# Another placing of TensorE's work over the slots of a batch, with the bond chunks one behind their damage chunks

## The diff under test

The bond chunks of a group of four are taken in other slots: none in the first, one behind in the second and third, and two in the fourth. The order of ScalarE's Gelus and of TensorE's contractions follows this. The tables get other slots: a hidden layer's block stands whole in one slot instead of in two halves, and the maximum, the exponential, the value rows, the transposes, the bands, the output projection and the projections move. Some of the PSUM banks are exchanged, three waits of TensorE are dropped, one now names another bank use, and the load of x for the first residual stands between the band reads instead of at the head of the iteration.

```diff
--- before.py
+++ after.py
@@ -44,7 +44,7 @@
 
 def bonds_of(k):
 
-    return (k,)
+    return ((), (k - 1,), (k - 1,), (k - 1, k))[k % 4]
 
 
 ACT_ORDER = [c for k in range(NCH) for c in [(DMG, k)] + [(BOND, j) for j in bonds_of(k)]]
@@ -59,43 +59,40 @@
 STEP = NSLOT
 V1, V2, V3, V4 = NSLOT, 2 * NSLOT, 3 * NSLOT, 4 * NSLOT
 PE_MLP = {
-    "yT": V2 + 13, "gate0": V2 + 15, "up0": V2 + 15, "gate1": V2 + 17, "up1": V2 + 17, "gate2": V2 + 19,
-    "up2": V2 + 19, "gate3": V2 + 21, "up3": V2 + 21, "h1_0": V2 + 23, "h1_1": V2 + 25, "h1_2": V2 + 28,
-    "h1_3": V2 + 30, "h2_0": V3 + 1, "h2_1": V3 + 3, "h2_2": V3 + 5, "h2_3": V3 + 7, "mlpout": V3 + 9,
+    "yT": V2 + 18, "gate0": V2 + 19, "up0": V2 + 19, "gate1": V2 + 21, "up1": V2 + 21, "gate2": V2 + 23,
+    "up2": V2 + 23, "gate3": V2 + 25, "up3": V2 + 25, "h1_0": V2 + 27, "h1_1": V2 + 29, "h1_2": V2 + 31,
+    "h1_3": V3 + 1, "h2_0": V3 + 3, "h2_1": V3 + 5, "h2_2": V3 + 7, "h2_3": V3 + 9, "mlpout": V3 + 11,
 }
-PE_MLP_SECOND = {
-    "h1_0": V2 + 24, "h1_1": V2 + 26, "h1_2": V2 + 29, "h1_3": V2 + 31, "h2_0": V3 + 2, "h2_1": V3 + 4,
-    "h2_2": V3 + 6, "h2_3": V3 + 7, "mlpout": V3 + 10,
+PE_MLP_SECOND = {name: PE_MLP[name] for name in PE_MLP if name[0] == "h" or name == "mlpout"}
+PE_ATT = {
+    "cproj": V2 + 0, "maxT": V1 + 3, "maxTT": V1 + 5, "maxB": V1 + 8, "val0": V1 + 10, "ev0a": V1 + 13,
+    "ev0b": V1 + 13, "ev1a": V1 + 14, "ev1b": V1 + 14, "ev2a": V1 + 16, "ev2b": V1 + 16, "ev3a": V1 + 17,
+    "ev3b": V1 + 17, "val1": V1 + 20, "heads0": V1 + 19, "heads1": V1 + 25,
 }
-PE_ATT = {
-    "cproj": V2 + 6, "maxT": V1 + 5, "maxTT": V1 + 7, "maxB": V1 + 9, "val0": V1 + 13, "ev0a": V1 + 15,
-    "ev0b": V1 + 16, "ev1a": V1 + 17, "ev1b": V1 + 18, "ev2a": V1 + 19, "ev2b": V1 + 20, "ev3a": V1 + 21,
-    "ev3b": V1 + 23, "val1": V1 + 28, "heads0": V1 + 25, "heads1": V1 + 30,
-}
-
-PE_BLOCK = [V1 + 25, V1 + 26, V1 + 27, V1 + 28, V1 + 30, V1 + 31, V2 + 1, V2 + 2]
-PE_PROJ = [-STEP + 22, -STEP + 25, -STEP + 30, -STEP + 30]
+
+PE_BLOCK = [V1 + 19, V1 + 20, V1 + 21, V1 + 22, V1 + 25, V1 + 26, V1 + 28, V1 + 29]
+PE_PROJ = [-STEP + 24, -STEP + 27, -STEP + 28, -STEP + 28]
 BANK = {
     "yT": 1, "gate0": 0, "up0": 1, "gate1": 0, "up1": 1, "gate2": 0, "up2": 1, "gate3": 0, "up3": 1, "h1_0": 0,
-    "h1_1": 1, "h1_2": 0, "h1_3": 1, "h2_0": 0, "h2_1": 1, "h2_2": 0, "h2_3": 1, "mlpout": 0, "cproj": 3,
-    "maxT": 2, "maxTT": 2, "maxB": 2, "val0": 3, "val1": 3, "ev0a": 2, "ev0b": 3, "ev1a": 2, "ev1b": 3, "ev2a": 2,
-    "ev2b": 3, "ev3a": 2, "ev3b": 2, "heads0": 2, "heads1": 2,
+    "h1_1": 1, "h1_2": 0, "h1_3": 1, "h2_0": 0, "h2_1": 1, "h2_2": 0, "h2_3": 1, "mlpout": 0, "cproj": 2,
+    "maxT": 3, "maxTT": 3, "maxB": 3, "val0": 2, "val1": 3, "ev0a": 2, "ev0b": 3, "ev1a": 2, "ev1b": 3, "ev2a": 2,
+    "ev2b": 3, "ev3a": 2, "ev3b": 3, "heads0": 2, "heads1": 2,
 }
 ACT_AT = {
-    "tanh": [4 * g + 3 for g in range(NG)], "proj": [-STEP + 23, -STEP + 26], "copy_max": V1 + 8,
-    "exp": V1 + 12, "values": [V1 + 14, V1 + 29], "yT": V2 + 14, "gate": [V2 + 15, V2 + 17, V2 + 19, V2 + 21],
-    "h1": [V2 + 25, V2 + 27, V2 + 30, V3 + 0], "h2": [V3 + 3, V3 + 5, V3 + 7, V3 + 8],
+    "tanh": [4 * g + 3 for g in range(NG)], "proj": [-STEP + 25, -STEP + 27], "copy_max": V1 + 6,
+    "exp": V1 + 11, "values": [V1 + 11, V1 + 23], "yT": V2 + 18, "gate": [V2 + 19, V2 + 21, V2 + 23, V2 + 25],
+    "h1": [V2 + 28, V2 + 30, V3 + 0, V3 + 2], "h2": [V3 + 4, V3 + 6, V3 + 8, V3 + 10],
 }
 DVE_AT = {
     "combine": [4 * g + 6 for g in range(NG)],
     "group_max": [V1 + 3, V1 + 3, V1 + 3, V1 + 3, V1 + 4, V1 + 4, V1 + 4, V1 + 4],
-    "lag_max": V1 + 9, "subtract": [V1 + 13, V1 + 13, V1 + 13, V1 + 13, V1 + 14, V1 + 14, V1 + 14, V1 + 14],
-    "evict_a": [V1 + 19, V1 + 21, V1 + 23, V1 + 25], "evict_b": [V1 + 20, V1 + 22, V1 + 24, V1 + 27],
-    "normalise": [V1 + 31, V2 + 6], "residual": V2 + 10, "norm1": V2 + 13,
-    "gate": [V2 + 18, V2 + 20, V2 + 22, V2 + 24], "mlp_residual": V3 + 14, "norm2": V3 + 17, "copy_a": [0, 0],
-    "copy_d": [-STEP + 27, -STEP + 30],
+    "lag_max": V1 + 7, "subtract": [V1 + 12, V1 + 12, V1 + 12, V1 + 12, V1 + 13, V1 + 13, V1 + 13, V1 + 13],
+    "evict_a": [V1 + 16, V1 + 18, V1 + 20, V1 + 21], "evict_b": [V1 + 16, V1 + 18, V1 + 20, V1 + 21],
+    "normalise": [V1 + 26, V2 + 1], "residual": V2 + 5, "norm1": V2 + 8,
+    "gate": [V2 + 22, V2 + 24, V2 + 26, V2 + 28], "mlp_residual": V3 + 15, "norm2": V3 + 18, "copy_a": [0, 0],
+    "copy_d": [-STEP + 28, -STEP + 31],
 }
-POOL_AT = {"rstd1": V2 + 11, "rstd2": V3 + 14}
+POOL_AT = {"rstd1": V2 + 6, "rstd2": V3 + 15}
 
 PE_ORDER, PE_STAGE = {}, {}
 for _place, _table in enumerate((PE_MLP, PE_ATT)):
@@ -376,17 +373,12 @@
                     v["evicted"] = [(bank_use(b, f"ev{t}b") + 1) for t in range(TT)]
                     v["block"] = [(NB * b + k - 1) for k in range(NB)]
                     this_cols = (b * T)
-                if exists(it, 2):
-                    v["row"] = (it - 2)
                 if store:
                     v["normed2"] = (bank_use(it - store_stage, "mlpout") + 1)
                     v["out_row"] = (it - store_stage)
                 if nxt:
                     sp.wait_ge(proj_ready, v["made"])
                     sp.dma_start(xTp[:, :], x_cols(next_cols)).then_inc(xp_in, 16)
-                if exists(it, 2):
-                    wait(sp, out_done, 16 * (it - store_stage))
-                    sp.dma_start(rows[:, :, :], x_rows(x, v["row"])).then_inc(xr_in, 16)
                 if att:
                     if it == 1:
                         sp.wait_ge(scratch_zero, 64)
@@ -404,7 +396,11 @@
                     band_read(v, 0)
                     band_read(v, 1)
                     scratch_write(v, 3)
-                    for k in range(2, NB):
+                    for k in range(2, 6):
+                        band_read(v, k)
+                    wait(sp, out_done, 16 * (it - store_stage + 1))
+                    sp.dma_start(rows[:, :, :], x_rows(x, b)).then_inc(xr_in, 16)
+                    for k in range(6, NB):
                         band_read(v, k)
 
             iterations(body)
@@ -850,7 +846,7 @@
                         pe.wait_ge(xp_in, 16 * b)
                         pe.wait_ge(dsub_ready, 2 * b)
                         if b > 1:
-                            pe.wait_ge(w_free[BANK["ev2b"]], bank_use(b - 2, "ev2b") + 1)
+                            pe.wait_ge(w_free[BANK["val1"]], bank_use(b - 2, "val1") + 1)
                     else:
                         pe.wait_ge(zv_ready, NCH * b)
                 pe.matmul(bank, wpair[:, 2 * kind + half, :], xTp[:, :], start=True,
@@ -937,10 +933,6 @@
                 def value_rows(b, j):
                     name = f"val{j}"
                     pe.wait_ge(xv_in, 16 * (b + 1))
-                    if j == 0:
-                        pe.wait_ge(gmax_ready, b + 1)
-                    else:
-                        pe.wait_ge(dsub_ready, min(2 * b + 6, 2 * BATCHES))
                     w = free(b, name)
                     for i in range(4):
                         s0 = 64 * (4 * j + i) + 1
@@ -965,7 +957,6 @@
 
                 def output_projection(b):
                     pe.wait_ge(w_free[BANK["heads1"]], bank_use(b, "heads1") + 1)
-                    pe.wait_ge(gmax_ready, min(b + 2, BATCHES))
                     w = free(b, "cproj")
                     for a in range(TT):
                         mm = pe.matmul(w[:, P * a:P * a + P], t2[:, P * a:P * a + P], wcp[:, :], start=True, stop=True)
```

## The computation

```python
x = x + attention(x);  x = layernorm(x)
x = x + mlp(x);        x = layernorm(x)

# attention: disp = x @ W_disp, val = x @ W_val, windows of 64 earlier positions
strain  = disp_win - disp[:, :, :, None, :]
bond    = gelu(strain @ W_strain + rel_pos_emb @ W_pos) @ W_bond
damage  = sigmoid(gelu(strain @ W_dmg + b_dmg) @ W_dmg_out + b_dmg_out)
weights = softmax(where(cmask, bond - 10.0 * damage, -inf))
out     = einsum('bntd,bntde->bnte', weights, val_win) @ W_cproj

# mlp, 128 -> 512 -> 512 -> 512 -> 128
h = silu(tlin(x, w1)) * tlin(x, w2)
h = gelu(tlin(h, h1));  h = gelu(tlin(h, h2));  return tlin(h, w3)
```

## Baseline

| what | value |
|---|---|
| median of 3 runs | 2539.93 us (2539.82 to 2541.53) |
| the profiled execution's own time | 2543.77 us |
| its span in the profile | 2542.1 us |
| TensorE matmul (PE) busy | 2156.9 us, 85% |
| ScalarE (ACT) busy | 2059.5 us, 81% |
| GpSimd (POOL) busy | 2046.1 us, 80% |
| VectorE (DVE) busy | 1819.7 us, 72% |
| granted TensorE clock, mean | 0.948 |

### Profiler output for the unedited kernel

How to read it: one execution, slowest core, us unless ns; L and a number is a source line. 1 busy time by engine, 2 the same in 40 slices (tenths; PEclk the granted TensorE clock), 3 DMA queues, 4 the chain that set the end, 5 groups by cost and what they waited for, 6 DMA issues and landing times. The chain is left out here.

```text
span 2542.1 us, 47106 instructions
## 1 busy us (share of the span) xinstructions
PE 2156.9 (85%) x20428; PEld 833.8 (33%) x20428; DVE 1819.7 (72%) x2285; ACT 2059.5 (81%) x1492; POOL 2046.1 (80%) x600
## 2 busy tenths in 40 slices
PE   5547779899897989989898898989889898998887
PEld 1002323333332333333333333323333332333453
DVE  6696776877867687786768778676876867687332
ACT  6968988898988889898888988898898889889321
POOL 7978998797988879798887978888798888979100
PEclk8978989999999999999899998999999899999999
DMA  4000404122140412204041220404122040412250
GB/s 150 1 7 15 102 8 92 26 63 59 29 87 11 92 26 63 60 23 92 12 88 30 63 59 21 93 12 87 31 62 60 22 93 13 84 30 56 62 109 9
DMA packets 426190, 133.66 MB, mean 53 GB/s; under 512 B 400000, under 2 KB 417536, under 8 KB 425472
## 3 DMA queue, kind: packets, MB, share of 16 engines
q1 hardware_dynamic: 425984, 130.65, 23.4%
HBM read 83.96 MB, written 42.47 MB: 50 GB/s over the span
## 5 line engine op out<-in xcount | busy, mean ns | idle before, releaser
L469 POOL TENSOR_TENSOR zp<-dsub,pair 128x2048 f32<-128x2048 f32 (+1 forms) x384 | 1518.9, 3980 | 125.6 <-PE LD L899 113.5
L547 DVE SCALAR_TENSOR_TENSOR zv<-pair,relR,PA 128x992 f32<-128x992 f32 (+7 forms) x1008 | 1174.7, 1215 | 215.9 <-PE LB L899 213.4
L758 ACT ACTIVATE zp<-zp 128x1856 f32<-128x1856 f32 (+8 forms) x512 | 914.1, 1785 | 28.9 <-DVE w3t L692 15.7
L758 ACT ACTIVATE zv<-zv 128x1856 f32<-128x1856 f32 (+8 forms) x512 | 913.0, 1783 | 1.4 <-DVE zv L547 1.4
L899 PE MATMUL LD<-zp,ctr 128*32 128x496 f32 (+7 forms) x4032 | 543.1, 603 | 219.0 <-ACT zp L758 218.8
L899 PE MATMUL LB<-zv,ctr 128*32 128x496 f32 (+7 forms) x4032 | 546.6, 605 | 58.1 <-ACT zv L758 50.4
L469 POOL TENSOR_TENSOR zp<-pair,dsub 128x2048 f32<-128x2048 f32 x128 | 488.6, 3817 | 68.2 <-PE LD L899 68.2
L999 PE MATMUL W<-hid,h1t 128*128 128x512 f32 x512 | 252.9, 619 | 0.6 <-DVE hid L663 0.6
L763 ACT ACTIVATE th<-LD,bcol 128x512 f32<-128x512 f32 (+7 forms) x128 | 84.5, 660 | 207.0 <-PE LD L899 206.8
L999 PE MATMUL W<-hid,h2t 128*128 128x512 f32 x512 | 248.1, 616 | 0.0
L474 POOL TENSOR_TENSOR ve<-mv,epst 128x4 f32<-128x4 f32 x32 | 6.4, 199 | 293.1 <-DVE mv L635 293.1
(11 more groups left out here) (110 smaller groups left out, 1745.2 us busy)
## 6 DMA issues: line engine op xcount, KB each, us to landing
band<-band_scratch SPq DMA_DIRECT2D x128, 512.0 KB, 4.5
band_scratch<-ev SPq DMA_DIRECT2D x64, 512.0 KB, 3.8
band_scratch<-logit SPq DMA_DIRECT2D x4, 1152.0 KB, 13.0
xTp<-in_xT SPq DMA_DIRECT2D x16, 256.0 KB, 4.5
xTv<-gmax SPq DMA_DIRECT2D x256, 16.0 KB
xTv<-in_xT SPq DMA_DIRECT2D x16, 256.0 KB, 2.7
rows<-in_x SPq DMA_DIRECT2D x16, 256.0 KB, 4.0
out<-rows SPq DMA_DIRECT2D x16, 256.0 KB, 2.3
```

The lines of the kernel that those rows point to most:

```text
L469: pool.tensor_tensor(o, first_in, second_in, ALU.subtract).then_inc(zp_ready, 1)
L547: ins = dve.scalar_tensor_tensor(out=z[:, i, :, 0:w], in0=pair_at(par, BOND, lag, [[T, 2], [1, w]]), scalar=relR[:, 63 - lag:64 - lag], in ...
L758: act.activation(z, z, ACT.Gelu, bias=0.0, scale=sign).then_inc(g_ready, 1)
```

## Expected

TensorE was taken as nearest bound, about 134.7 us of a 149.0 us batch. Saving 9 us less a 6.5 us stop gave 2.5 to 3 us over some 15 batches: 2540 - 40 = 2500 us, 8 in 10 between 2405 and 2565.

## Measured

Run time went up by 8.9%.

| kernel | median, us | ratio to before (95% interval) | span in the profile | granted clock, mean |
|---|---|---|---|---|
| before | 2540.73 (2539.82 to 2541.89) | | 2542.1 | 0.948 |
| changed | 2766.03 (2764.72 to 2772.72) | 1.0892 (1.0873 to 1.0911) | 2765.2 | 0.917 |

The change makes the kernel 225 us slower. The tile view of the maximum, over the whole run, tells where along the span (columns: count, duration in ns as minimum/median/maximum, first and last start); the first line is before, the second after.

The account below looks back on a forecast made before the run.

Parts of the forecast that it names:

- the nearest bound: In the steady stretch: TensorE bounds a batch at about 134.7 us, of 149.0 us with 14.3 us idle.
- The stop before the max transpose: Max transpose moved from slot 5 to 3: TensorE stands there 6 to 7 us a batch, waiting for the maximum's shifting DMAs.
- 24 to 26 us less 17.5: Before the max transpose: its input comes 26 us after the last bond contraction, or slightly sooner; TensorE arrives after 17.5 us.
- the 2 us that the prediction allowed: At the max transpose: the maximum, in the same place of VectorE's order, comes no more than 2 us sooner.
- The 9 us that were to be saved: TensorE's idle time before contractions, mostly waiting for damage chunks' Gelu: 9 of 14.3 us a batch saved.
- The mechanism itself: Between groups: the last damage chunk is contracted two bond Gelus before its tanh, so the wait shrinks; no separate size.
- the hole behind the exponential: TensorE's 6.96 us gap while the exponential occupies ScalarE; MLP output behind chunk 11 (4.1 us) covers part.
- The strongest way to the other side: Early stop costs 8 us, exponential waiting for VectorE's subtraction reopens its hole; only 6 us saved, 2570 us; slower: 0.26.

## Review

### Why the prediction was wrong

The forecast was 2500 us, 40 us faster; the kernel took 2766.03 us, 225 us slower. The main cause is that each half of the change makes an engine stand, in its fixed order, for a result that isn't there yet: TensorE stops 9.4 us a batch for the shifted rows of the maximum, and VectorE waits 679.0 us over the run, 213.4 before, for bond contractions that now come later. Two edits to the changed kernel show it. With the max transpose put back to slot 5 it took 2649.6 us, 116 us less. With the bond chunks put back to their own slots VectorE's waits for them were 257.9 us and the kernel took 2671.0 us, 95 us less. With both it took 2580.1 us: 186 of the 225 us are these two things.

- **Where the bound lies.** The prediction held TensorE for the nearest bound and its idle time for what is at stake. That is what the traces show: TensorE is busy for 132.5 us of a batch before (of 149.0) and 133.7 us after (of 164.7), and its waits grew from 16.6 to 31.0 us, which is nearly the whole loss. The Trainium skill, "Perfetto Trace Analysis", section "Identifying Performance Opportunities", says to look for the gaps of the most contended engine and for what would release each of them; here the list of TensorE's waits accounts for 14.4 of the 15.7 us a batch.

- **The stop before the max transpose.** The prediction said that TensorE would stand 6 to 7 us there. The mechanism was right, the size was off: 9.4 us. Its own terms, 24 to 26 us less 17.5, make 6.5 to 8.5 us, of which it took the lower end. The rows of the maximum arrived 25.0 us after the last bond contraction, within the 2 us that the prediction allowed on the 26 us of before. But TensorE was there after 15.6 us and not after 17.5, since work that stands back to back overlaps: a whole hidden block took 3.70 us and not 4.0, and the eight contractions 0.93 us each from start to start and not 1.04. The stop also costs behind itself: the next 4.6 us ran at a granted clock of 0.51 (below).

- **The 9 us that were to be saved: this step failed.** TensorE's waits for Gelus were to fall from 14.3 us by most of that; they rose to 17.3 us. The most that any kernel here saved of them is 2.3 us: 12.0 us in a batch, in the kernel before with the new bond order and the subtraction of the maximum one slot sooner. With the new slots and each bond chunk in its own slot they were 16.1 us. The mechanism itself happened: ScalarE's waits for the tanh, 14.1 us of a batch before, are gone from the list. But ScalarE then waited elsewhere. All of its waits in a batch were 19.8 us before and are 35.8 us after, and all but 2.5 us of them stand where it reads what TensorE makes, by the tables, in the same slot or the one before. The list of ScalarE's waits in one batch, its longest line before and then all of the changed kernel's:

```profile
ACT th L763 <- PE LD L899: 14.1, 5, 4.0
```

```profile
ACT gmax L764 <- PE PD L910: 12.3, 1, 12.3
ACT hid L783 <- PE W L969: 7.6, 1, 7.6
ACT hid L793 <- PE W L990: 7.3, 4, 3.2
ACT pair L743 <- PE PD L852: 3.7, 1, 3.7
ACT logit L769 <- DVE logit L603: 2.5, 1, 2.5
ACT hid L787 <- PE W L977: 2.4, 2, 1.8
```

  The 12.3 us are ScalarE held up behind the max transpose, so TensorE's stop is handed on to ScalarE. Two of the others, the transposes of y (7.6 us) and the second projection (3.7 us), were made one slot before ScalarE reads them and are now made in the same slot; the others in the list kept their distance in slots. How much each of them costs was not tried singly.

- **The bond order was priced on the wrong side.** The prediction asked what a bond chunk one slot later does for the tanh, and not what it does to the ring that it occupies. VectorE writes chunk k + 4 into the place of bond chunk k, and everything that stands behind those differences in its program goes down with them: the subtraction of the maximum, then the exponential, then TensorE. With the bond order alone, in the kernel before, the hole behind the exponential grew from 7.0 to 13.5 us and the kernel took 2682.1 us; with the subtraction moved up by one slot besides, so that its second half again stands behind a contraction of slot 10, the hole was 7.0 us again and the kernel took 2566.4 us. The cost of the bond order in that kernel is thus shown, by an intervention, to run through the subtraction, for 116 of 142 us. In the changed kernel the path is another for the most part. With the bond chunks put back to their own slots there the hole fell from 7.4 to 4.7 us, 2.7 of some 6 us a batch, and with the max transpose in slot 5 besides, the bond order does not widen it at all (5.1 us with it, 6.0 without), though it costs 69 us. What grows there with the bond order are TensorE's waits for VectorE's evictions, which stand behind bond differences too (71.2 against 22.4 us over the run, and 73.7 against 19.6 with the later max transpose), and for the rows of the maximum (162.3 against 135.2, and 43.4 against 10.6). That the cost runs through these was not tested singly.

- **The strongest way to the other side** named both mechanisms, the stop at its full size and the hole opened again by the subtraction, and put them at 2570 us. Both happened, but the price was too small: it still left 6 of the 9 us of savings in and had no wait for the evictions.

- **Not foreseen: the transposes of the weights.** In pairs on two banks they wait 4.3 us a batch for VectorE's evictions, and more than half of it comes with the bond order: with each bond chunk in its own slot and the same pairs it is 2.0 us. With the max transpose in slot 5, moving the evictions one slot sooner brought nothing (1.0415 against 1.0428 times before): they then waited 2.8 us for the store that empties their buffer. So the slot of the eviction alone isn't the limit; whether TensorE's wait there costs time at all stays open.

What is left, 2580.1 against 2541 us with both causes taken out, has not been taken apart. Its batches take 150.2 us against 149.0, and the waits for damage chunks are 13.7 us against 12.5.

### What to carry to other kernels

In a kernel whose engines run fixed interleaved programs, price a move on both of its sides: what the moved step now waits for, measured from the trace as the time at which its input is there against the time at which the engine will come, and what stands behind the buffer or the ring place that it now holds longer. A saving counts only if the engine that is freed has no other wait in the next few slots; ask where it will stop next before writing the gain into the sum. And leave a chain of DMAs (here 12 us from the maximum to its transpose) the slots that it had, or start it sooner together with its reader.

### What the runs showed of the hardware

TensorE's clock falls in such a stop, and the change buys more falls per batch: in the batch shown before it falls once, behind the exponential (0.57 from 1105.8 to 1109.9 us), in the batch after in four places. The windows view of the changed kernel (busy us and instructions of PE, PEld, DVE, ACT, POOL, then the granted clock, the DMA share and GB/s):

```profile
1290.00:1305.00 15.00, 15.00 (x84) 5.26 (x80) 14.62 (x18) 13.70 (x12) 12.39 (x4) 1.00 0.02 4
1305.00:1314.40 9.40, 0.00 (x1) 0.00 (x1) 6.86 (x15) 6.90 (x4) 4.99 (x3) 0.69 0.13 24
1314.40:1319.00 4.60, 4.60 (x21) 1.35 (x21) 0.69 (x1) 0.00 (x0) 1.53 (x1) 0.51 0.18 57
1319.00:1330.00 11.00, 9.90 (x53) 3.36 (x50) 6.00 (x8) 5.78 (x5) 11.00 (x4) 1.00 0.01 1
```

Behind the 9.4 us without a matmul the granted clock is 0.51 for 4.6 us, the lower level of 1.2 GHz, and 1.00, which is 2.4 GHz, from 1319 us on. In this stretch the four transposes took 1.12 us where they took 0.66 us with the stop cut to 2.1 us, and two contractions of damage chunks took 3.59 us where one takes 1.04: some 2 us a batch beside the stop itself. The hole behind the exponential has the same fall before and after the change (after it, two contractions in 3.44 us). The two others are behind a wait of 3.86 us for an eviction, where the clock is 0.55 from 1219.6 to 1223.0 us and two sets of transposes take 1.76 and 1.91 us instead of 1.16 and 1.06, and behind a wait of 2.39 us for a damage chunk (0.65 from 1272.4 to 1275.4 us). The Trainium skill, "TensorE: Matmul & The Clock Gate", "Part 1: The HAM clock gate", names these two levels as the only ones and idleness as what brings the lower one; the trace agrees, with 0.51 and 1.00 in these stretches; the 0.69 of the stop is a mean of both, with 0.50 in its last 4.4 us.
